# Layer norms in two halves, context rows in four buffers, squares first, key chunks of 512 and a rest

### What does this kernel compute?

```python
# layer 0: r = layernorm(x); x += attention(r, r, causal) + attention(r, ctx), 16 heads of 8, then
h = gelu(ternary_linear(layernorm(x), w_up)); x += ternary_linear(h, w_down)
# ternary_linear: rms = sqrt(sum(x*x, -1)) / sqrt(d);  (x / (rms + 1e-8)) @ w_q.T
# layer 1: norms of x (ln1, then lnx and lny), of ctx (lny); two blocks of
a = softmax(einsum('bhsd,bhtd->bhst', q, k) * D ** -0.5)      # 16 heads of 32
x_out = x + (a @ v) @ li1_w + li1_b
x = x_out + gelu(ln3(x_out) @ li2_w + li2_b) @ li3_w + li3_b
# the first attends to x, the second to the 1601 rows of ctx; a quantized feed-forward ends the layer
```

### What does the change do?

`norms` treats 8 tiles as two halves of 4 with statistics buffers and semaphores of their own. `context_norms` has four row buffers, and each is loaded again when its own batch is normed. The ternary `feed_forward` squares turn i ahead of the head of turn i+1. In c1 the maxima jobs become those of c0: 24 of 512 keys and 2 of 4 x 66 keys for a step, six of them two steps ahead instead of eight.

```diff
-    if small:
-        max_jobs = [(qt, (hh,), c) for c in range(3) for qt in range(QT) for hh in range(HG)]
-        max_jobs += [(qt, tuple(range(HG)), 3) for qt in range(QT)]
-    else:
-        max_jobs = [(qt, (hh,), c) for c in range(4) for qt in range(QT) for hh in range(HG)]
-    MW = -(-S // 4) + -(-S // 4) % 2
-    max_cols = [(chunks[c][0], BANK) if c < 3 else (S - REST, REST) for c in range(4)] if small else \
-        [(min(c * MW, S - MW), MW) for c in range(4)]
+    max_jobs = [(qt, (hh,), c) for c in range(3) for qt in range(QT) for hh in range(HG)]
+    max_jobs += [(qt, tuple(range(HG)), 3) for qt in range(QT)]
-    EARLY, MAX_SLOTS = 6 if small else 8, 10
+    EARLY, MAX_SLOTS = 6, 10
...
-        norm = Norm(nc, ctx, f"{name}_norm", TN)
+        HN = TN // 2
+        norm = [Norm(nc, ctx, f"{name}_norm{half}", HN) for half in range(2)]
...
-                        norm.statistics(order, r, x)
+                        for half in range(2):
+                            norm[half].statistics(order, r, x[half])
                         if k == 0:
                             dve.wait_ge(turned, i)
-                        order.link_apart(norm.apply(dve, i * LN + k, z, x), r)
-                        x = z
+                        for half in range(2):
+                            order.link_apart(norm[half].apply(dve, i * LN + k, zs[half], x[half]), r)
+                            if g is not None:
+                                for t in range(HN):
+                                    ins = nc.vector.tensor_mul(zs[half][:, t, :], zs[half][:, t, :], gain[:, n_gain, 0, :])
+                                order.link(ins)
...
-                    pe.wait_ge(z_ready, i + 1)
-                    for t in range(TN):
-                        ins = nc.tensor.transpose(psT[:, t * P:t * P + P], z[:, t, :], r.ident[:, :])
+                    for half in range(2):
+                        wait_apart(pe, r, z_ready, 2 * i + half + 1)
+                        for t in range(half * HN, half * HN + HN):
+                            ins = nc.tensor.transpose(psT[:, t * P:t * P + P], z[:, t, :], r.ident[:, :])
...
-        ct = sb("rows", [P, 2, KT, CC])
+        ct = sb("rows", [P, 4, KT, CC])
...
-                with sp.Fori(0, B // 2) as i:
-                    wait_apart(sp, r, z_ready, 2 * i)
+                for slot in range(4):
+                    load_rows(slot, slot)
+                with sp.Fori(0, B // 4 - 1) as i:
+                    for slot in range(4):
+                        wait_apart(sp, r, z_ready, 4 * i + slot + 1)
+                        load_rows(4 * i + 4 + slot, slot)
...
+                def squares(i):
+                    for f in range(FB):
+                        dve.wait_ge(gelued, i * FB + f + 1)
+                        nc.vector.tensor_mul(sq[:, f, :], hT[:, f, :], hT[:, f, :]).then_inc(squared, 1)
...
-                        for f in range(FB):
-                            dve.wait_ge(gelued, i * FB + f + 1)
-                            nc.vector.tensor_mul(sq[:, f, :], hT[:, f, :], hT[:, f, :]).then_inc(squared, 1)
...
                     order.turn(i)
+                    if ternary:
+                        squares(i)
                     head(i + 1, False)
                     tail(i)
```

More of the change, by code:

```diff
@@ L1585, in score_maxima @@
                         slot = take()
-                        a, n = max_cols[c]
+                        a, n = (chunks[c][0], BANK) if c < 3 else (S - REST, REST)
                         for j, hh in enumerate(heads):
@@ L1810, in take_maxima @@
                         job = ring.take()
-                        n = max_cols[c][1]
+                        n = BANK if c < 3 else REST
                         dve.wait_ge(full[job[0]], filled(job))
@@ L1991, in norms @@
         column = sb("column", [P, max(len(columns), 1), 2])
-        norm = Norm(nc, ctx, f"{name}_norm", TN)
+        HN = TN // 2
+        norm = [Norm(nc, ctx, f"{name}_norm{half}", HN) for half in range(2)]
         psT = ctx.enter_context(nc.psum_tensor(f"{name}_psT", [P, TN * P], F32))
         loaded, vec, z_ready, turned, kept = (sem(n) for n in ("loaded", "vector_order", "z_ready", "turned", "kept"))
-        links = LN + LN - 1 + 2 * len(gains)
+        links = 2 * (LN + LN - 1 + 2 * len(gains))
         with nc.Block() as block:
@@ L2014, in _ @@
                     order.turn(i)
-                    x = src[:, bass.ds(i * TN, TN), :]
+                    x = [src[:, bass.ds(i * TN + half * HN, HN), :] for half in range(2)]
+                    zs = [z[:, half * HN:half * HN + HN, :] for half in range(2)]
                     n_gain = 0
                     for k, (g, b, keep) in enumerate(stages):
-                        norm.statistics(order, r, x)
+                        for half in range(2):
+                            norm[half].statistics(order, r, x[half])
@@ L2019, in _ @@
                         if k == 0:
                             dve.wait_ge(turned, i)
-                        order.link_apart(norm.apply(dve, i * LN + k, z, x), r)
-                        x = z
-                        if g is not None:
-                            for t in range(TN):
[L2025 to L2029, removed]
+                        for half in range(2):
[4 more added lines that the diff above has]
+                                order.link(ins)
+                                for t in range(HN):
+                                    ins = nc.vector.tensor_add(zs[half][:, t, :], zs[half][:, t, :], gain[:, n_gain, 1, :])
+                                order.link_apart(ins, r)
+                            if keep is not None:
+                                nc.vector.tensor_copy(keep[:, bass.ds(i * TN + half * HN, HN), :], zs[half])
@@ L2030, in _ @@
+                        x = zs
+                        if g is not None:
                             n_gain += 1
-                        if keep is not None:
-                            nc.vector.tensor_copy(keep[:, bass.ds(i * TN, TN), :], z[:, :, :])
-                    norm.statistics(order, r, x)
+                    for half in range(2):
+                        norm[half].statistics(order, r, x[half])
                     if not stages:
                         dve.wait_ge(turned, i)
-                    norm.apply(dve, i * LN + LN - 1, z, x).then_inc(z_ready, 1)
+                    for half in range(2):
+                        norm[half].apply(dve, i * LN + LN - 1, zs[half], x[half]).then_inc(z_ready, 1)
@@ L2042, in _ @@
                     for k in range(LN):
-                        norm.root(pool, r, i * LN + k)
+                        for half in range(2):
+                            norm[half].root(pool, r, i * LN + k)
             @block.tensor
@@ L2090, in context_norms @@
         loaded, vec, z_ready, turned, kept = (sem(n) for n in ("loaded", "vector_order", "z_ready", "turned", "kept"))
-        row_in = [sem("rows_in0"), sem("rows_in1")]
+        row_in = [sem(f"rows_in{slot}") for slot in range(4)]
         stored = [sem("stored0"), sem("stored1")]
@@ L2098, in _, with load_rows @@
                 sp.dma_start(column[:, 1:2], b.rearrange("(c a) -> c a", a=1)).then_inc(loaded, 16)
-                with sp.Fori(0, B // 2) as i:
-                    wait_apart(sp, r, z_ready, 2 * i)
[L2101 to L2107, removed]
+                def load_rows(batch, slot):
+                    sp.dma_start(ct[:, slot, 0:whole, :],
+                                 ctx_rows[batch, 0:whole * P, :].rearrange("(t p) c -> p t c", p=P)
+                                 ).then_inc(row_in[slot], 16)
+                    sp.dma_start(ct[0:rows[-1], slot, whole, :], ctx_rows[batch, whole * P:S, :]
+                                 ).then_inc(row_in[slot], 16)
@@ L2109, in _ @@
+                for slot in range(4):
[4 more added lines that the diff above has]
+                        load_rows(4 * i + 4 + slot, slot)
             @block.vector
             def _(dve):
-                order = Order(dve, vec, 2)
+                order = Order(dve, vec, 4)
                 for half in range(2):
                     order.link(nc.vector.memset(norm[half].mv[:, :, :], 1.0))
-                with dve.Fori(0, B // 2) as i:
+                with dve.Fori(0, B // 4) as i:
@@ L2115, in _ @@
                     order.turn(i)
[L2116 to L2121, removed]
+                    for pair in range(2):
+                        for half in range(2):
+                            slot = 2 * pair + half
+                            dve.wait_ge(row_in[slot], 32 * (i + 1))
+                            norm[half].statistics(order, r, ct[:, slot, :, :], rows)
+                        dve.wait_ge(turned, 2 * (2 * i + pair))
+                        for half in range(2):
+                            norm[half].apply(dve, 2 * i + pair, z[:, half, :, :], ct[:, 2 * pair + half, :, :],
```

(3 more changed lines are left out.)

### What did one profiled run look like?

How to read it: one execution, slowest core, us unless ns; L and a number is a source line. 1 busy time by engine, 2 the same in 40 slices (tenths; PEclk the granted TensorE clock), 3 DMA queues, 4 the chain that set the end, 5 groups by cost and what they waited for, 6 DMA issues and landing times. The chain is left out here.

```text
span 6020.5 us, 116856 instructions
## 1 busy us (share of the span) xinstructions
PE 4861.6 (81%) x39915; PEld 3075.0 (51%) x39915; DVE 3911.8 (65%) x8597; ACT 2703.9 (45%) x3488; POOL 1901.5 (32%) x1318
## 2 busy tenths in 40 slices
PE   5986999999999954169985599999999999997432
PEld 3653555555555543146653366655656666555212
DVE  5765877787877735656654566666666666663458
ACT  2442555555555522135442255555545555554220
POOL 1220000000000022224541266665656666564000
PEclk9996999999999966579987699999999999998765
DMA  1112121212121102177730333333433343331000
GB/s 59 59 41 69 41 70 36 70 36 70 36 70 36 33 4 54 34 161 164 164 84 1 80 100 100 99 97 97 104 95 98 99 101 101 99 98 34 4 0 14
DMA packets 318127, 423.19 MB, mean 70 GB/s; under 512 B 95110, under 2 KB 196363, under 8 KB 315531
## 3 DMA queue, kind: packets, MB, share of 16 engines
q1 hardware_dynamic: 316298, 409.38, 27.8%
q10 hardware_dynamic: 1280, 6.56, 0.4%
HBM read 160.55 MB, written 97.80 MB: 43 GB/s over the span
## 5 line engine op out<-in xcount | busy, mean ns | idle before, releaser
L1814 DVE TENSOR_REDUCE c_maxima<-c_psA 128x1 f32<-128x402 f32 (+2 forms) x3712 | 2101.8, 613 | 741.7 <-PE c_psA L1588 701.0
L1453 ACT ACTIVATE YT<-c_psS 128x1024 f32<-128x1024 f32 (+1 forms) x1664 | 1634.2, 1022 | 1335.7 <-PE c_psS L1618 682.7
L1588 PE MATMUL c_psA<-c_KS,c_QS 96*128 96x402 f32 (+2 forms) x4096 | 1274.1, 392 | 135.6 <-DVE c_KP L1791 57.3
L1369 POOL TENSOR_TENSOR c_sums<-c_sums,YT 128x1024 f32<-128x1024 f32 x448 | 1063.2, 2373 | 95.8 <-POOL c_sums L1369 76.3
L1588 PEld LDWEIGHTS c_psA<-c_KS,c_QS 96*128 96x128 f32 x4096 | 690.4, 191 | 606.1 <-issue 271.4
L1631 PE MATMUL c_psO<-YT,XO 128*32 128x256 f32 (+1 forms) x9984 | 771.5, 389 | 2.2 <-ACT YT L1453 1.8
L1618 PE MATMUL c_psS<-c_QS,c_KS 98*128 98x256 f32 (+1 forms) x3328 | 500.9, 288 | 13.8 <-issue 12.2
L1614 PE MATMUL c_psS<-c_QS,c_KS 98*128 98x512 f32 (+1 forms) x1664 | 495.5, 410 | 8.9 <-issue 8.6
L1618 PEld LDWEIGHTS c_psS<-c_QS,c_KS 98*128 98x128 f32 (+1 forms) x3328 | 446.9, 186 | 77.9 <-issue 61.7
L1631 PEld LDWEIGHTS c_psO<-YT,XO 128*32 128x32 f32 (+1 forms) x9984 | 234.7, 108 | 318.1 <-issue 204.4
L879 DVE TENSOR_REDUCE a_neg_max<-a_psA 128x2 f32<-128x512 f32 (+1 forms) x448 | 283.6, 686 | 114.9 <-PE a_psA L677 113.9
(11 more groups left out here) (288 smaller groups left out, 6082.2 us busy)
## 6 DMA issues: line engine op xcount, KB each, us to landing
c_KS<-c_KP SPq DMA_DIRECT2D x1536, 64.0 KB, 2.0
c_KS<-c_KP SPq DMA_DIRECT2D x768, 72.1 KB, 2.1
c_KS<-c_k_parts SPq DMA_DIRECT2D x48, 800.5 KB, 11.0
c_k_parts<-c_KP SPq DMA_DIRECT2D x16, 1601.0 KB
a_KS<-a_k_parts SPq DMA_DIRECT2D x48, 512.0 KB
a_QS<-a_q_parts SPq DMA_DIRECT2D x48, 512.0 KB
c_QS<-c_q_parts SPq DMA_DIRECT2D x192, 128.0 KB
c_q_parts<-c_QP SPq DMA_DIRECT2D x80, 256.0 KB
```

The source lines that it names most:

```text
L1369: nc.gpsimd.tensor_tensor(sums[:, :, :], before, E[:, (k * KT + q) % ER, :, :], ALU.add).then_inc(added, 1)
L1453: nc.scalar.activation(E[0:n, (k * KT + kt) % ER, :, :], psS[0:n, (k * KT + kt) % SR, :, :], ACT.Exp, scale=scale).then_inc(exped, 1)
L1588: ins = mm(psA[:, slot, j * n:j * n + n], QS[0:MAX_AT, slot_q, g if small else 0, hh, qt * P:qt * P + P], KS[0:MAX_AT, slot_k, g if small ...
L1814: nc.vector.tensor_reduce(maxima[:, qt, heads[0]:heads[0] + len(heads), c], src, AX.X, ALU.max).then_inc(free[job[0]], 1)
```

### What were the times without the change?

| what | value |
| --- | --- |
| time, median of 3 runs | 6029.72 us |
| profiled execution: its time / its span | 6022.2 / 6020.5 us |
| mean granted TensorE clock | 0.905 of full speed |
| busy: PE / DVE / ACT / POOL | 4861.6 / 3911.8 / 2703.9 / 1901.5 us |
| PE busy from 3200 to 5600 us (c1 lies in it) | 2118.15 of 2400 us, clock 0.95 |
| f0: first result matmul to last result added | 2153.1 to 2321.7 us |
| context norms, first row load to last ScalarE row | 2324.1 to 2458 us |
| norms n0, n1, n2: 4 turns each, of | 1, 3 and 2 norms |

### Did it help?

The edit saved 2.6% of the run time.

The changed kernel took 5871.22 us (median of 4 runs, 5868.44 to 5879.53) against 6028.06 us before (4 runs). The ratio is 0.9744, 95% interval 0.9727 to 0.9761: about 157 us faster by the medians. The forecast was 5967 us.

The account below looks back on a forecast made before the run. Three small stages were taken as bound by VectorE waiting in a serial chain, c1 by TensorE. Norms, feed-forward, context norms and c1 summed as 6030 - 32 - 26 - 30 + 25 = 5967 us, between 5925 and 6005.

Parts of the forecast that it names:

- 25 us slower: In c1: 64 steps cost about 40 us more, some 15 us of waits come back, net about 25 us slower.
- Norms in halves: In the 24 norms: second half's statistics run under the first half's root, 1.3 us gained each, about 32 us in all.
- Context rows ahead: In the context norms: eight pairs wait 34.7 us for rows; all but the first wait goes, about 30 us.
- Ternary feed-forward: Loop falls from 23.4 to 18.4 us; six turns gain 5 us each, the first loses 4: about 26 us.
- the term of c1's waits: In c1: two jobs between scores instead of two or three, ring of three banks, give back some 15 us.
- How TensorE's columns were priced: In c1: matmuls at 0.18 (402 keys), 0.23 (512), 0.115 us (66); a step 5.8 to 6.4 us, 64 steps about 40.

### Why was the prediction wrong?

The time fell by 157 us where 63 were forecast. The main cause of the difference is c1, the cross-attention of layer 1: 24 jobs of 512 keys and 2 joined ones of 66, in place of 32 jobs of 402, made it 51 to 61 us faster, and not 25 us slower. That is 76 to 86 of the 94 us. TensorE waits for a free bank of the ring of three, and the forecast had some 15 us of these waits given back; they were several times as long: halving VectorE's reductions alone, with every matmul left in, took 71 us from c1. Fewer jobs, evenly spread, took much of these waits away.

The three small stages came about as forecast. Norms in halves: about 32 us expected, 30 found (6.4, 15.7 and 7.7 in the three places); VectorE's wait for roots fell from 52.6 to 10.1 us in 24 norms, so 0.4 us of wait stayed for each, where 0.5 was expected. Context rows ahead: 30 expected, 30.6 found; of eight waits one is left. Ternary feed-forward: 26 expected, 32 found; the loop I had seen (head, transposes, matmuls, last gelu, square) is right, but takes 17.4 us and not 18.4. With the jobs of c1 alone put back the kernel took 5923 us, 99 less than the kernel before.

The step that failed is the term of c1's waits: "some 15 us" given back by jobs that come in twos. How TensorE's columns were priced did not fail where the runs can test it: 0.23 us for a matmul of 512 keys against 0.18 for one of 402, 0.115 for one of 66, some 0.6 us more for a step. The table shows it. It holds medians over 61 full steps of c1, worked out from the timeline of TensorE between starts of matmuls that all variants have in the same places, and the number of maxima jobs in each stretch. "Eight ahead" are the jobs that run two steps ahead. In the column "half reduced" VectorE reduced only half of the keys of each 402-key job, which leaves the other half out of the row maxima; all matmuls stayed.

| stretch of a step | 402, eight ahead (c1 as before) | same, half reduced | 402, six ahead | 512, eight ahead | 512, six ahead (the change) |
| --- | --- | --- | --- | --- | --- |
| first keys to query | 5 jobs, 5.03 us | 5, 5.01 | 5, 5.39 | 4, 4.96 | 4, 4.93 |
| to first values | 5, 4.21 | 5, 3.83 | 6, 4.47 | 4, 4.01 | 4, 4.00 |
| to second keys | 4, 4.19 | 4, 4.12 | 5, 4.67 | 3, 4.22 | 4, 4.46 |
| to second values | 5, 5.05 | 5, 4.99 | 5, 5.34 | 4, 5.07 | 4, 5.09 |
| to maxima rows (joined jobs in the 512 columns) | 5, 4.95 | 5, 4.59 | 5, 4.95 | 4, 5.00 | 4, 5.00 |
| to the next step's first keys | 8, 8.32 | 8, 7.93 | 6, 7.52 | 7, 7.98 | 6, 7.54 |
| mean of a whole step | 32.88 | 31.75 | 33.34 | 32.32 | 32.06 |

Third row: a fourth job of 512 adds 0.24 us (4.22 to 4.46), which is the price forecast. Fifth row: two jobs of 512 and two joined ones in place of five of 402, half reduced, add 0.41 us (4.59 to 5.00), where the prices give 0.48. In the third row a fifth job of 402 adds 0.48 (4.19 to 4.67), which is 0.3 more than its price. Last stretch: six jobs of 402 and six of 512 take the same 7.5 us, eight of 402 take 8.3. Where a key tile asks for a third bank of three, TensorE can wait until VectorE has emptied one.

With 402 keys and eight jobs ahead six of 13 key tiles had three jobs; after the change every tile has two. Halving the reductions of the 402-key jobs, with TensorE's instructions as they were, took 71 us from c1 (2088 to 2017). The new matmuls in 32 jobs gave 2103 us and in 26 jobs, likewise eight ahead, 2054. Columns that cost about 40 us by the price were outweighed by waits of some 90 to 100 us; that last figure is an estimate, price plus measured gain. Nor was it mainly the waits on the copies of the maxima rows, which the wait list names (54 us, 44 of them before weight loads): with one job moved away from them 18 us were left and c1 stayed as it was (2088, 2090).

The 15 us had no row behind them. As idle the trace shows, for TensorE, 129 us in all of c1 (2098 less 1969 busy), of which 57 follow the key copies. But waits inside a run of matmuls are mostly not shown as idle. Here are three neighbouring groups in c1 of the kernel before, and the weight loads of the last; then two groups in the places of the first and the last, from the run with half of each job reduced. All are from timelines (start, length, instructions, idle before).

```profile
4472.86 0.79 PE L1588 MATMUL c_psA<-c_KS,c_QS 96*128 96x402 f32 x3
...
4475.38 0.67 PE L1550 MATMUL c_psA<-c_xq,c_wq 128*128 128x256 f32 x2 [1.16 <-DVE c_maxima L1814]
...
4477.95 1.14 PE L1588 MATMUL c_psA<-c_KS,c_QS 96*128 96x402 f32 x3
...
4477.84 0.50 PEld L1588 LDWEIGHTS c_psA<-c_KS,c_QS 96*128 96x128 f32 x2
4478.64 0.19 PEld L1588 LDWEIGHTS c_psA<-c_KS,c_QS 96*128 96x128 f32 x1 [0.30 <-DVE c_maxima L1814]
```

```profile
4278.17 0.71 PE L1587 MATMUL c_psA<-c_KS,c_QS 96*128 96x402 f32 x3
...
4282.21 0.72 PE L1587 MATMUL c_psA<-c_KS,c_QS 96*128 96x402 f32 x3
```

Three matmuls of 402 keys take 0.72 us when banks are free, and 1.14 in the last group of the kernel before: the 0.42 us between are a wait that the matmuls' record counts as busy, nearly all of it. The weight loads show it: the third one waited 0.30 us until VectorE had reduced a bank. My price came from the short groups, and I did not ask why others were longer. Over c1 the run with half reduced shows it at once: TensorE's busy time was 54 us lower for the same instructions.

The Trainium skill ("Perfetto Trace Analysis", Identifying the Most-Contended Engine) says that matmul busy time is a poor measure of how near TensorE is to its limit, and to take the share of peak work and the busy share of the weight loads. These runs agree that matmul busy misleads, here because it holds waits: from the jobs of 402 keys to the same with half reduced, matmul busy fell by 54 us, weight loads fell by 9 (1251 to 1242), and their share of c1 rose from 59.9 to 61.6%.

What stays open: how much of the gain is the smaller number of jobs and how much their even spread over the key tiles. Both matter: six instead of eight ahead gains 17 us with 26 jobs and loses 29 with 32. Nor do the runs part the number of jobs from VectorE's work: in c1 it was busy for 1351 us with 32 jobs of 402 keys, 1326 and 1327 with 26 jobs, and 1354 with the new matmuls in 32.

### What carries over to other kernels?

Where one engine fills a short ring and another empties it, price both the columns and the waits, and size the waits by comparing like groups of matmuls with each other: a run of three that takes 1.14 us where another takes 0.72 is waiting, though its engine is called busy. Spread jobs so that none of the steps asks for as many banks at once as the ring has, and join narrow jobs until they fill a bank (the same matmuls in 26 jobs took 2054 us, in 32 jobs 2103). To find what such waits are worth, shorten the emptying instruction and leave the filling engine as it is.

### What did the runs show of the hardware?

TensorE's busy time contained waits: 1968 us against 1914 for the same matmuls at the same granted clock, 0.99 of full speed. Moving a single job by one key tile took the listed waits on the row copies from 54 us to 18, and left the time where it was (0.9838 and 0.9822 of the kernel before, with intervals that overlap). A reduction of 66 keys of one head took 0.18 us of VectorE's busy time (90.5 us for 504), the joined one of four heads 0.43 (54.7 us for 126), so joining costs 0.43 against 0.72 for four single ones, and takes one bank instead of four.
